# The beginning of a GRU recurrence: order, pacing and queue of its first loads

### What does this kernel compute?

```python
def cell(h, x):
    gi = x @ W_ih + b_ih
    gh = h @ W_hh + b_hh
    i_r, i_z, i_n = jnp.split(gi, 3, axis=-1)
    h_r, h_z, h_n = jnp.split(gh, 3, axis=-1)
    r = jax.nn.sigmoid(i_r + h_r)
    z = jax.nn.sigmoid(i_z + h_z)
    n = jnp.tanh(i_n + r * h_n)
    h_new = (1.0 - z) * n + z * h
    return (h_new, h_new)
...
x = x + gru(cond, x, W_ih, W_hh, b_ih, b_hh)      # x: [64, 64, 512], float32
...
ada = (cond @ ada_w + ada_b)[:, None, :]          # ada_w: [512, 3072]
shift1, scale1, gate1, shift2, scale2, gate2 = jnp.split(ada, 6, axis=-1)
x1 = _ln(x) * (1.0 + scale1) + shift1
# attention on x1, then x = x + gate1 * attn_out; a GELU layer pair on x2, then x = x + gate2 * (...)
```

### What was edited?

All first loads are started by Sync, in another order: the first pair of `x`, then `cond`, then the slices of `w_ih` and `w_hh`, where a slice is started only when the third one before it has landed. The second pair of `x` has a buffer of its own and follows the fourth slice's wait; the biases stand between the later slices. `ada_b` for the four turned vectors comes as 24 rows of 128 in one transfer, is turned on TensorE in step 1 and copied by VectorE, in place of six transfers of single elements. The first gates are computed slice by slice of `w_hh`.

```diff
         @block.sync
+            def load_pair(p):
+                for e in range(2):
+                    sp.dma_start(x_pair[p % 2][e * B:(e + 1) * B, :], x[:, 2 * p + e, :]).then_inc(s_xpair[p % 2], 16)
+
+            load_pair(0)
             for c in range(2):
                 parts, cols = fold(c)
                 sp.dma_start(h[1][parts, :], cond[:, cols]).then_inc(s_h0, 16)
-            for e in range(2):
-                sp.dma_start(x_pair[e * B:(e + 1) * B, :], x[:, e, :]).then_inc(s_xpair, 16)
-            for c in range(KC):
-                sp.dma_start(gru_raw[:, c], w_ih[c * P:(c + 1) * P, :]).then_inc(s_wraw[c], 16)
-            for c in range(KC):
-                sp.dma_start(whh[:, c], w_hh[c * P:(c + 1) * P, :]).then_inc(s_whh, 16)
+            biases = [(tile, b, g, c) for tile, b, g in ((bias_r, b_ih, R), (bias_r_hh, b_hh, R), (bias_n, b_ih, N),
+                                                         (bias_hn, b_hh, N), (bias_z, b_ih, Z), (bias_z_hh, b_hh, Z))
+                      for c in range(2)]
+            for c in range(2 * KC):
+                if c >= 3:
+                    sp.wait_ge((s_wraw + s_whh)[c - 3], 16)
+                if c == KC:
+                    load_pair(1)
+                k = c % KC
+                to, w, s = (gru_raw, w_ih, s_wraw) if c < KC else (whh, w_hh, s_whh)
+                sp.dma_start(to[:, k], w[k * P:(k + 1) * P, :]).then_inc(s[k], 16)
+                for tile, b, g, half in biases[3 * (c - 3):3 * (c - 2)] if c >= 3 else []:
+                    first = COL[g] + half * HD
+                    sp.dma_start(tile[fold(half)[0], :], b[first:first + HD].partition_broadcast(B))\
+                        .then_inc(s_bias_in, 16)
+            sp.dma_start(adab_rows[:], ada_b.rearrange("(r p) -> r p", p=P)).then_inc(s_rows, 16)
             for d in range(2):
                 load_res(0, d)
+            for i in range(2):
+                sp.dma_start(adab_gate[i * B:(i + 1) * B, :],
+                             ada_b[(2 + 3 * i) * D:(3 + 3 * i) * D].partition_broadcast(B)).then_inc(s_adab, 16)
             sp.wait_ge(s_whi, KC)
             sp.wait_ge(s_wlo, KC)
 ...
                 if d == 0 and p + 2 < PAIRS:
-                    sp.wait_ge(s_xtr, p + 2)
-                    for e in range(2):
-                        sp.dma_start(x_pair[e * B:(e + 1) * B, :], x[:, 2 * (p + 2) + e, :]).then_inc(s_xpair, 16)
+                    sp.wait_ge(s_xtr, p + 1)
+                    load_pair(p + 2)
         @block.scalar
-            # the 12 transfers of the biases, the 2 of the second pair of x,
-            # 6 of adab_col (element by element) and 2 of adab_gate go
+            act.wait_ge(s_xtr, 1)
+            take_xT()
             take_hT(0)
             for i in range(2):
                 act.wait_ge(s_hT[i], 1)
                 nc.scalar.copy(condT_v[:, i], ps_hT[i]).then_inc(s_condT, 1)
-            act.wait_ge(s_xtr, 1)
-            take_xT()
         @block.vector
-            take_hT(0)
             dve.wait_ge(s_xT_hi, 1)
             take_xT_lo()
+            take_hT(0)
 ...
                 if s + 1 < T:
                     take_hT(s + 1)
+                if s == 1:
+                    dve.wait_ge(s_rowsT, 1)
+                    nc.vector.tensor_copy(adab_col[:].rearrange("p i k -> p (i k)"), ps_gate[N][:, 0:6 * KC])\
+                        .then_inc(s_cols, 1)
         @block.tensor
+            def first_gates():
+                pe.wait_ge(s_hT[0], 1)
+                pe.wait_ge(s_hT[1], 1)
+                pe.wait_ge(s_condT, 2)
+                for k in range(KC):
+                    pe.wait_ge(s_whh[k], 16)
+                    for g in (R, N, Z):
+                        last = project_slice(g, k)
+                        if k == KC - 1:
+                            last.then_inc(s_gate, 1)
 ...
             pe.wait_ge(s_ident, 1)
+            turn_x(0)
             pe.wait_ge(s_h0, 32)
             turn_h(1)
-            pe.wait_ge(s_xpair, 32)
-            turn_x()
 ...
-            pe.wait_ge(s_condT, 2)
-            pe.wait_ge(s_whh, 16 * KC)
             for s in range(T):
 ...
-                for g in (R, N, Z):
-                    project_h(g, s)
+                if s == 0:
+                    first_gates()
+                else:
+                    for g in (R, N, Z):
+                        project_h(g, s)
+                if s == 1:
+                    pe.wait_ge(s_hn, 2)
+                    pe.wait_ge(s_rows, 16)
+                    nc.tensor.transpose(ps_gate[N][:, 0:6 * KC], adab_rows[:], ident[0:6 * KC, 0:6 * KC])\
+                        .then_inc(s_rowsT, 1)
```

More of the change, by code:

```diff
@@ L62, in recurrence @@
         raw = sb("raw", [P, 6 * KC * D])
-        gru_raw = raw[:, 0:KC * G3].rearrange("p (c n) -> p c n", n=G3)
+        gru_raw = raw[:, 0:KC * G3].rearrange("p (k n) -> p k n", k=KC)
         ada_raw = raw[:].rearrange("p (i k n) -> p i k n", i=6, k=KC)
@@ L66, in recurrence @@
             sb(n, [P, HD]) for n in ("bias_r", "bias_z", "bias_r_hh", "bias_z_hh", "bias_n", "bias_hn"))
-        x_pair = sb("x_pair", [P, D])
+        x_pair = [sb(f"x_pair{i}", [P, D]) for i in range(2)]
         xT_hi = sb("xT_hi", [P, KC, P], F32R)
@@ L80, in recurrence @@
         r_t, z_t, n_t, dd, e_t = (sb(n, [P, HD]) for n in ("r_t", "z_t", "n_t", "dd", "e_t"))
+        adab_rows = sb("adab_rows", [6 * KC, P])
         adab_col = sb("adab_col", [P, 6, KC])
@@ L93, in recurrence @@
         s_id0, s_ident = sem("s_id0"), sem("s_ident")
-        s_wraw = [sem(f"s_wraw{c}") for c in range(KC)]
-        s_whh = sem("s_whh")
+        s_wraw, s_whh = ([sem(f"s_{n}{c}") for c in range(KC)] for n in ("wraw", "whh"))
         s_whi, s_wlo = sem("s_whi"), sem("s_wlo")
         s_bias_in, s_bias, s_h0 = sem("s_bias_in"), sem("s_bias"), sem("s_h0")
-        s_xpair, s_xres = sem("s_xpair"), [sem(f"s_xres{d}") for d in range(2)]
+        s_xpair, s_xres = ([sem(f"s_{n}{i}") for i in range(2)] for n in ("xpair", "xres"))
         s_xtr, s_xT_hi, s_xT_lo = sem("s_xtr"), sem("s_xT_hi"), sem("s_xT_lo")
@@ L111, in recurrence @@
         s_adab, s_condT, s_gate_st = sem("s_adab"), sem("s_condT"), sem("s_gate_st")
+        s_rows, s_rowsT, s_cols = sem("s_rows"), sem("s_rowsT"), sem("s_cols")
         def wait(eng, s, value):
@@ L216, in _ @@
         def _(act):
[L217 to L222, removed]
             def take_hT(n):
@@ L243, in _ @@
                 nc.scalar.copy(condT_v[:, i], ps_hT[i]).then_inc(s_condT, 1)
-            act.wait_ge(s_xtr, 1)
-            take_xT()
[L246 to L250, removed]
-            take_gi(R, 0)
[L252 to L257, removed]
+            for k in range(KC):
+                act.wait_ge(s_wraw[k], 16)
+                nc.scalar.copy(wih_hi[:, k, :], gru_raw[:, k]).then_inc(s_whi, 1)
+            take_gi(R, 0)
             for s in range(T):
@@ L299, in take_ada @@
                         .then_inc(s_ada, 1)
-            take_hT(0)
             dve.wait_ge(s_xT_hi, 1)
             take_xT_lo()
[L304 to L308, removed]
+            take_hT(0)
+            for k in range(KC):
+                dve.wait_ge(s_whi, k + 1)
+                nc.vector.tensor_tensor(wih_lo[:, k, :], gru_raw[:, k], wih_hi[:, k, :].bitcast(F32), ALU.subtract)\
+                    .then_inc(s_wlo, 1)
             dve.wait_ge(s_bias_in, 12 * 16)
@@ L344, in _ @@
                     take_hT(s + 1)
+                if s == 1:
+                    dve.wait_ge(s_rowsT, 1)
+                    nc.vector.tensor_copy(adab_col[:].rearrange("p i k -> p (i k)"), ps_gate[N][:, 0:6 * KC])\
+                        .then_inc(s_cols, 1)
                 if p == PAIRS - 1:
                     if d == 0:
-                        dve.wait_ge(s_adab, 8 * 16)
+                        dve.wait_ge(s_adab, 2 * 16)
                     for i in range(3 * d, 3 * d + 3):
@@ L356, in turn_h, with turn_x @@
                     nc.tensor.transpose(to[:, 0:P], h[d][:, i * P:(i + 1) * P], ident[:]).then_inc(s_htr, 1)
-            def turn_x():
+            def turn_x(p):
+                pe.wait_ge(s_xpair[p % 2], 32 * (p // 2 + 1))
                 for k in range(KC):
-                    last = nc.tensor.transpose(ps_xT[:, k * P:(k + 1) * P], x_pair[:, k * P:(k + 1) * P], ident[:])
+                    last = nc.tensor.transpose(ps_xT[:, k * P:(k + 1) * P], x_pair[p % 2][:, k * P:(k + 1) * P], ident[:])
                 last.then_inc(s_xtr, 1)
@@ L369, in project_x, with project_slice @@
                     last.then_inc(s_gi_mm, 1)
+            def project_slice(g, k):
+                for c in range(2):
+                    first = COL[g] + c * HD
+                    last = nc.tensor.matmul(ps_gate[g][fold(c)[0], 0:HD], hT[:, k, :], whh[:, k, first:first + HD],
+                                            start=(k == 0), stop=(k == KC - 1))
+                return last
             def project_h(g, s):
@@ L375, in project_h @@
```

(28 more changed lines are left out.)

### What does the profiler show before the change?

The page is one execution under the profiler, slowest core; times in us unless marked ns, Lnnn a source line. Parts: engine busy times, 40 slices in busy tenths (PEclk is TensorE's granted clock), DMA queues, the critical chain, the costliest instruction groups (busy, mean ns, idle before and its releaser), DMA issues.

```text
span 3065.2 us, 49220 instructions
## 1 busy us (share of the span) xinstructions
PE 2994.4 (98%) x20496; PEld 2379.3 (78%) x20496; DVE 1350.3 (44%) x2124; ACT 1041.4 (34%) x1808; POOL 490.7 (16%) x681
## 2 busy tenths in 40 slices
PE   6999999995999999999999999999999999999999
PEld 4766667664888888878888888888888878888887
DVE  3443444434334464463345635434464363344633
ACT  3333334333323333342223433323333342333332
POOL 1322222221000121040002202100022040002302
PEclk9999999997999999999999999999999999999999
DMA  6111111114112133141122323211133141122321
GB/s 208 39 39 42 39 42 36 41 30 119 42 46 73 59 101 103 52 138 46 53 65 83 107 83 105 85 46 60 59 96 118 49 132 45 56 63 80 110 76 62
DMA packets 169020, 224.35 MB, mean 73 GB/s; under 512 B 25568, under 2 KB 100192, under 8 KB 168800
## 3 DMA queue, kind: packets, MB, share of 16 engines
q1 hardware_dynamic: 156128, 219.86, 23.1%
q10 hardware_dynamic: 12672, 1.36, 0.4%
HBM read 195.74 MB, written 25.43 MB: 72 GB/s over the span
## 4 chain that ended last, share of the span: by engine, by line
issue 38%; PE 33%; POOL 4%; DMA 2%; DVE 1%; SPq 0%; ACT 0%; POOLq 0%; DVEq 0%; ACTq 0%
PE ps_u L1133 30%; PE ps_pv L1221 1%; PE ps_s L1195 1%; POOL y L932 1%; DMA gt<-gate_dram 1%; POOL y L906 1%; DMA res_dram<-xr 1%; POOL y L935 0%; PE ps_pt L1204 0%; POOL rstd L920 0%; POOL y L909 0%; PE ps_ln L1230 0%; POOL xr L926 0%; DVE wv_lo L1029 0%; POOL veps L916 0%
## 5 line engine op out<-in xcount | busy, mean ns | idle before, releaser
L1133 PE MATMUL ps_u<-xnT_hi,wq_hi 128*128 128x512 f32 x768 | 308.9, 402 | 4.6 <-DVE xnT_lo L1122 4.6
L1133 PE MATMUL ps_u<-xnT_hi,wq_lo 128*128 128x512 f32 x768 | 300.7, 392 | 0.0
L1133 PE MATMUL ps_u<-xnT_lo,wq_hi 128*128 128x512 f32 x768 | 299.9, 390 | 0.0
L906 POOL TENSOR_TENSOR y<-y,gt 128x512 f32<-128x512 f32 x32 | 45.0, 1405 | 1355.1 <-DVE y L1083 1354.0
L1000 ACT CAST at_hi<-ps_pv 128x512 fp32r<-128x512 f32 x128 | 68.7, 589 | 546.9 <-PE ps_pv L1221 546.9
L1083 DVE TENSOR_TENSOR y<-ps_u,y 128x512 f32<-128x512 f32 x192 | 131.8, 688 | 229.7 <-PE ps_u L1133 229.7
L1133 PE MATMUL ps_u<-wo_hi,at_hi 128*128 128x512 f32 x576 | 224.9, 390 | 1.8 <-issue 1.8
L1133 PE MATMUL ps_u<-wo_lo,at_hi 128*128 128x512 f32 x576 | 224.1, 389 | 0.0
L1133 PE MATMUL ps_u<-wo_hi,at_lo 128*128 128x512 f32 x576 | 224.1, 389 | 0.0
L1133 PE MATMUL ps_u<-xnT_hi,wk_hi 128*128 128x512 f32 x512 | 205.9, 402 | 0.0
L1133 PE MATMUL ps_u<-wv_hi,xnT_hi 128*128 128x512 f32 x512 | 203.2, 397 | 1.3 <-DVE wv_lo L1029 1.3
(11 more groups left out here) (172 smaller groups left out, 6343.6 us busy)
## 6 DMA issues: line engine op xcount, KB each, us to landing
raw<-in_L_cond_qkv_w_dram SPq DMA_DIRECT2D x120, 512.0 KB, 3.7
raw<-in_L_cond_ffn_w_dram SPq DMA_DIRECT2D x64, 512.0 KB, 3.6
raw<-in_L_cond_out_w_dram SPq DMA_DIRECT2D x40, 512.0 KB, 3.5
xr<-res_dram SPq DMA_DIRECT2D x64, 256.0 KB, 2.8
x_res<-in_x_dram SPq DMA_DIRECT2D x128, 64.0 KB, 2.3
res_dram<-xh SPq DMA_DIRECT2D x128, 64.0 KB, 2.0
gt<-gate_dram SPq DMA_DIRECT2D x64, 128.0 KB, 3.2
res_dram<-xr SPq DMA_DIRECT2D x32, 256.0 KB, 2.0
```

Of the source, the lines that this page charges most:

```text
L906: nc.gpsimd.tensor_tensor(y[:, t, :], y[:, t, :], gt[n2 % 2][:], ALU.mult).then_inc(s_gated, 1)
L1133: last = nc.tensor.matmul(bank(st)[:], a(ha, k), w(hw, k), start=(k == 0 and i == 0), stop=(k == KC - 1 and i == 2))
```

### How fast was the old version?

| | before |
|---|---|
| median of 3 runs | 3069.78 us (3067.85 to 3069.89) |
| the profiled execution's own time | 3067.07 us |
| its span | 3065.2 us |
| TensorE busy (share of the span) | 2994.4 us (98%) |
| VectorE, ScalarE, GpSimd busy | 1350.3, 1041.4, 490.7 us |
| TensorE busy in 0 to 10, 10 to 20, 20 to 30, 30 to 40, 40 to 50 us | 1.77, 4.42, 7.49, 5.93, 7.21 us |
| granted TensorE clock in the same stretches | 1.00, 1.00, 0.98, 0.84, 0.67 |
| TensorE busy in 50 to 60, 60 to 70, 90 to 110 us | 10.00, 10.00, 20.00 us |
| DMA rate in the same five first stretches | 217, 366, 336, 350, 190 GB/s |

### What was predicted before the run?

TensorE is busy without a gap from 50 us, so step 0's gain shifts the rest: some 14 us, less some 1.5 (wait) and about 0.3 (ada_b), leaves 12; 3069.8 - 12 = 3057.8. Predicted 3057.5 us, 3053.5 to 3062.

### What happened to the run time?

The kernel needs nearly the same time, 0.18% less.

The changed kernel takes 3063.7 us (median of 14 runs, 3061.03 to 3065.93), the kernel before 3069.63 us beside it (3067.33 to 3071.26): a ratio of 0.9982, 95% interval 0.9974 to 0.9991, or 5.9 us less. I had forecast 12 us less. (In the ScalarE part of the diff above, the two comment lines are not kernel text: they stand for removed transfers.)

What follows compares the result with a forecast made beforehand.

Steps and rivals of the forecast that it cites:

- what held step 0: Step 0: ScalarE, held by its ada_b transfers from 26.01 to about 40 us; freed, the state turns some 14 us earlier.
- the same bytes in the same time: Start of the kernel: bytes up to the last slice of w_hh stay the same, so it lands at 26 to 28 us.
- 6.83 us from the sum of r to the turned state: End of step 0: the same 6.8 us as before, from r at about 27.5 us to the state turned near 34.3 us.
- the wait for the third pair: Before step 2: the third pair of x queues behind ada_w, lands near 47 us, wanted at 45.5; TensorE waits some 1.5 us.
- the end of `ada_w`: Bulk load ahead of the third pair: 6.3 MB at about 350 GB/s, taken to end near 46 us as before.
- the turn of `ada_b`: Extra work on TensorE from turning ada_b, said to add about 0.3 us.

### Why was the prediction half right?

The forecast was 3057.5 us, between 3053.5 and 3062; the change took 3063.7 us, and its gain of 0.18% is one to which the forecast gave a chance of 0.11 (within 0.2%). The mechanism of the gain was right, three of the sizes that take from it were not.

**The main cause.** The change brought the end of step 0 forward by 10.15 us (its state is turned at 38.01 us for 48.16), and 6.9 us of that were given back two steps later: the load of the third pair of x stands behind the 6.3 MB of `ada_w` in Sync's queue, TensorE waited 3.55 us for it, and step 2 then ran 3.02 us longer at a lower clock. With this one load moved ahead of `ada_w` and all else kept, the wait was gone, step 2 took its old time (8.73 us from the pair's turn to the state's turn, 8.72 before the change), and the kernel took 3056.81 us instead of 3063.7.

**Right: what held step 0.** The forecast said that ScalarE, held from 26 to 40 us by its transfers of `ada_b`, kept step 0 from going on, and that taking them off would free it. ScalarE took the next x at 22.1 us instead of 40.1, and the kernel before with this part alone took 3059.29 us, 9.3 us less than before. With the rest of the change added (order, pacing, biases on Sync, gates by slices) a gain of 5.9 us is left.

**Wrong: the same bytes in the same time.** The forecast had the last slice of `w_hh` at 26 to 28 us, since the bytes ahead of it are the same. It came at 31.6 us, and step 0's lead was 10.15 us, not 14. The bytes were the same, the rate was not: 283 GB/s from 20 to 30 us, with the DMA engines busy throughout (share 1.04), where before the change it was 336 at the same share. With the biases back on ScalarE's queue, and the slices still paced, the rate there was 337 and the last slice landed at 28.2 us, as before the change; with the pacing left out and the biases still on Sync, it came at 29.6 us. So what slowed the slices is the biases between them, and the pacing added some 1.3 to 2 us to it, where two traces of the same instructions differ by 0.7. How much of the former is the shared queue and how much the later start of the biases was not separated. The miss would have been larger without luck: the forecast carried over 6.83 us from the sum of r to the turned state, and it took 5.23, because ScalarE had loaded its table while it waited.

**Wrong in size: the wait for the third pair.** The forecast named this collision and gave it 1.5 us: `ada_w` over near 46 us, the pair landed near 47. The order was right, the end of `ada_w` was not: its last load landed at 52.3 us, the pair's second half at 53.3, and the wait was 3.55 us. The pair was also asked for late, at 44.04 us and not at 36, because the issue of `ada_w` held Sync until 39.4 us and two stores and two residual loads stood in front of it. But that did not set the landing: in the four kernels where the pair stood behind `ada_w`, its second half was asked for between 40.9 and 44.7 us and landed 1.0 to 1.3 us after the last of `ada_w`, which ended between 47.1 and 52.3 us. So the slower rate struck twice, at the last slice of `w_hh` and at the end of `ada_w`. The Trainium skill, "DMA: Bandwidth & Descriptors", section "Queues, rings and completion order", says that on each DMA engine the pieces of one queue are consumed in ring order. The traces here fit that: issued at 25.28 us, ahead of `ada_w`, the pair was there when it was wanted at 48.55 us; issued at 44.04 us, behind it, it was 3.55 us late. They also show that the order does not hold for whole transfers: the pair's first half, issued behind all of `ada_w`, landed at 49.3 us, 3 us before the last of it.

**Missing: the clock.** The sum had no term for what a wait does to the work behind it. After the idle 3.55 us TensorE's granted clock was 0.50 (1.2 GHz) from 53.5 to 59.0 us, where it had been 1.00 (2.4 GHz); the r gate of step 2 took 3.68 us instead of 1.95, and the step 3.02 us more. That is nearly as much as the wait. With the pair ahead, the clock there was 1.00. With the pacing left out, after a wait of 4.48 us, the clock was 0.50 from 51.9 to 55 us only, and the step took 10.28 us, 1.56 more than before, so this price is not a fixed one.

**The sum as measured.** In the traces step 0 ends 10.15 us earlier; the turn of `ada_b` in step 1 takes 0.16 of that (0.3 forecast), and when the third pair is turned, a lead of 6.27 us is left (53.46 for 59.73), when step 2's state is turned, 3.25. So of the 12 us that were forecast the traces miss 8.8: 3.7 by the end of step 0, 2.2 by the wait and 3.0 by the slow step, less 0.1 for `ada_b`. At the last r gates of the recurrence the lead is still 3.3 us (682.4 for 685.7). The medians show 5.9 us, the two traced executions as wholes 2.0: they lie 2.6 us under and 1.4 over the medians of their kernels, and what in the other executions made that up stays open. For all six kernels the median is 2998.5 to 3001.2 us above the moment when step 2's state is turned in the trace, with the change (3063.7 - 65.20) and the kernel before (3069.63 - 68.45) at the two ends. A lead in the trace of one execution is thus good for the total to within some 2.7 us, and no better.

### What carries over to other kernels?

When a change brings a stage forward, look up what the next stages load, and ask where those loads will stand in their queue at the new time: the step that ends 10 us earlier also wants its third input 10 us earlier, and a bulk load that had been over before it was asked for now stands in front of it. Here the end of the bulk load set the landing, not the moment of asking. A load that is wanted soon goes ahead of the bulk load; here that was three lines and 6.9 us (5.8 when each kernel is compared with the kernel before that ran beside it). Another queue for it was not tried. And a wait on TensorE's path is priced with the slow matmuls after it: here 3.55 us of wait cost 6.6, and in another kernel 4.48 us cost 6.0.

Take a change of many parts apart before keeping all of it: the part that frees the blocked engine, alone, was worth more (9.3 us) than the whole (5.9 us). Then look for what the other parts collided with before dropping them: with the one load moved, the whole was worth 11.8 us.

### What did the hardware show that was not expected?

- DMA engines that are busy all the time need not move the same bytes: 283 GB/s at a share of 1.04 with the broadcast biases between the slices, 337 GB/s at 1.00 without them (both 20 to 30 us).
- The issue of the six loads of `ada_w` held Sync for 9.02 to 15.93 us in the six kernels (12.77 before, 14.04 in the change); nothing else in Sync's program could be issued in that time. In all six it was over 12 to 14 us before the last of these loads landed.
- Two small loads issued 0.6 us apart behind `ada_w` landed 4 us apart (49.3 and 53.3 us), the first of them before `ada_w` itself was over (52.3 us).
- A step behind a wait of 3.55 us ran at a granted clock of 0.50 for 5.5 us, and took 11.74 us instead of 8.72.
